# Output stage of a two-layer graph kernel: transposes into two sets of PSUM banks, done half by half ahead of the sums, and h formed ahead of the softplus

## The chip, the cores and the metric

One core of one Trainium2 chip runs the whole program. The metric is the device time in microseconds (us) of one execution; lower is better.

## What is computed

Two graph layers over N = 100000 nodes with D = 64 features and E = 25000 edges. The second layer ends in what this change touches: a weighted batch norm over the nodes of the summed messages, a softplus, and the residual.

```python
h = jnp.maximum(_layernorm(x, axis=-1), 0.0)
x = x + _L1_gnn_ref(h, edge_attr_64, edge_index_t, node_vec, edge_weight, ...)

# inside _L1_gnn_ref
nbr_sumed = jnp.zeros((N_atoms, AF), ...).at[nbr_fea_idx[:, 0]].add(msg)
nbr_sumed = weighted_bn(nbr_sumed, weights, g2, b2)
return jax.nn.softplus(atom_in_fea + nbr_sumed)      # atom_in_fea is h
```

So for every node row: out = x + softplus(h + a * nsum + c), where a and c are one number per feature, known only once the moments of all rows are summed.

## The kernel before

The program runs through its stages one after the other on all engines (edges of layer 0, nodes of layer 0, edges of layer 1, moments, output). Each engine has its own instruction stream; semaphores order them. The output stage is the last one. It works on 49 chunks of 2048 rows, a chunk being a tile of 128 partitions by 16 rows by 64 features (128x1024 f32, 512 KB). Chunk numbers g in the stage are turns: among the first 20 turns, the even ones take a chunk whose `nsum` rows already lie in SBUF (`kept`, ten chunks), so they load no `nsum`. After turn 19 every turn loads both inputs. Turns 22 to 45 run in a hardware loop (`Fori`), the others are written out.

Every tile named `cin`, `sin`, `aff`, `oh`, `oabs`, `oexp`, `ol`, `ox1`, `osp`, `oo` is a piece of one SBUF tensor, which the profile calls `big`; most exist twice (b = g % 2). One turn goes so:

- SP queue: `load_c` (L1546) brings the centred x of turn g+2 from `centred_table` into `cin[b]`, once `x1` and `h` of turn g have let go of that buffer; `load_n` (L1552) brings the `nsum` rows of turn g+3, once the transposes of turn g+1 are done; `store` (L1556) writes `oo` of turn g-1.
- TensorE: `turn` transposes the nsum rows, 8 pieces of 128x128, into PSUM banks 0 and 1 (L1666). `back` waits for ScalarE's `affine`, transposes back 4 pieces into a sum bank `zb[b][q]` (L1675), waits for `oh`, and adds h by a product with the identity, 512 columns (L1680); q = 0 and 1 are the two halves of a chunk.
- ScalarE, in period g: `affine(g+1, 0)` (L1629, reads the bank that `turn` filled), `magnitude(g, 0)` and `(g, 1)` (L1636), `affine(g+1, 1)`, then an exponential (L1647) and a logarithm (L1650) over the whole chunk.
- VectorE, in period g: `softplus(g-1)` (L1600, two halves, one input in PSUM and one in SBUF), `h(g+1)` (L1592, both inputs in SBUF), `total(g-1)` (L1610, both inputs in SBUF).
- GpSimd: `x1(g)` (L1584) adds the mean back to `cin` (both inputs in SBUF). It waits for `total(g-2)`, which frees its buffer `ox1[b]`.

Of the kernel before, what the change touches and what calls it, by code (L numbers as in the profile page):

```python
# [8 lines left out]
ALU = mybir.AluOpType  # L9
ACT = mybir.ActivationFunctionType  # L10
X = mybir.AxisListType.X

P = 128
# [20 lines left out]
def known(n):  # L34

    return isinstance(n, int)


def await_(eng, s, n):

    if not known(n) or n > 0:
        eng.wait_ge(s, n)
# [13 lines left out]
def build(nc, x, gat, key_cols, key_src, key_dst, ea32_t, ea64_t, edge_w, edge_w_cols, node_w, weights, out):  # L56
# [7 lines left out]
    with ctx:  # L64
        def sb(name, shape, dt=F32):
            return ctx.enter_context(nc.sbuf_tensor(name, shape, dt))

        def sem(name):
            return ctx.enter_context(nc.semaphore(name))

        bank = [ctx.enter_context(nc.psum_tensor(f"bank{i}", [P, 512], F32)) for i in range(8)]


        ident = sb("ident", [P, P])
# [68 lines left out]
        def area(i, shape=(J, D)):  # L143
            n = shape[0] * shape[1]
            return big[:, i * J * D:i * J * D + n].rearrange("p (a b) -> p a b", b=shape[1])
# [493 lines left out]
        def has(g):  # L639

            return not known(g) or 0 <= g <= LAST
# [755 lines left out]
        HJ = J // 2  # L1397
# [98 lines left out]
        s_oturn = sem("s_oturn")  # L1496
        s_oaff = sem("s_oaff")
# [6 lines left out]
        s_osp = sem("s_osp")  # L1504
# [5 lines left out]
        aff = [area(4, (HJ, D)), area(5, (HJ, D))]  # L1510
# [3 lines left out]
        ol = [area(12), area(13)]  # L1514
# [2 lines left out]
        oo = [area(18), area(19)]  # L1517
        half = lambda ap, q: ap[:, q * HJ:q * HJ + HJ, :]
        zb = [[bank[2 + 2 * b + q] for q in range(2)] for b in range(2)]
        pairs = HJ // 2  # L1520

        def kept(g):

            return known(g) and g < 2 * KEPT and g % 2 == 0

        def chunk_of(g):

            if not known(g) or g >= 2 * KEPT:
                return g - KEPT
            return FIRST_KEPT + g // 2 if kept(g) else g // 2  # L1530

        def turns(eng, period):

            for g in range(2 * KEPT + 2):
                period(g // 2, g % 2, g)
            with eng.Fori(KEPT + 1, CHUNKS // 2 - 1) as u:
                for b in range(2):
                    period(u, b, u * 2 + b)
            for g in range(CHUNKS - 3, CHUNKS):
                period(g // 2, g % 2, g)  # L1540
# [47 lines left out]
        def output_vector(dve):  # L1588
            def h(u, b, g):
                dve.wait_ge(s_oc[b], 16 * (u + 1))  # L1590
                await_(dve, s_oz, 2 * (g - 1))
                nc.vector.scalar_tensor_tensor(out=oh[b], in0=cin[b], scalar=0.0, in1=bcj(r1[:, bass.ds(chunk_of(g) * J, J)]),  # L1592
                                               op0=ALU.max, op1=ALU.mult).then_inc(s_oh, 1)

            def softplus(b, g):

                dve.wait_ge(s_olog, g + 1)
                await_(dve, s_oo, g - 1)
                for q in range(2):
                    ins = nc.vector.scalar_tensor_tensor(  # L1600
                        out=half(osp[b], q), in0=zb[b][q][:, :].rearrange("p (j d) -> p j d", d=D), scalar=0.0,
                        in1=half(ol[b], q), op0=ALU.max, op1=ALU.add)
                ins.then_inc(s_osp, 1)

            def total(u, b, g):
                dve.wait_ge(s_osp, g + 1)
                dve.wait_ge(s_ox1, g + 1)

                await_(dve, s_ost[b], 16 * u)
                nc.vector.tensor_tensor(oo[b], osp[b], ox1[b], ALU.add).then_inc(s_oo, 1)  # L1610

            def period(u, b, g):
                if has(g - 1):
                    softplus(1 - b, g - 1)
                if has(g + 1):
                    h(u + b, 1 - b, g + 1)
                if has(g - 1):
                    total(u - 1 + b, 1 - b, g - 1)

            h(0, 0, 0)  # L1620
            turns(dve, period)
            softplus(0, LAST)
            total(CHUNKS // 2, 0, LAST)

        def output_scalar(act):
            def affine(g, q):
                act.wait_ge(s_oturn, 2 * g + q + 1)
                await_(act, s_oback, 2 * (g - 1) + q + 1)
                nc.scalar.activation(aff[q].rearrange("p j d -> p (j d)"), bank[q][:, :], ACT.Identity,  # L1629
                                     bias=coef[:, 1:2], scale=coef[:, 0:1]).then_inc(s_oaff, 1)  # L1630

            def magnitude(b, g, q):
                act.wait_ge(s_oz, 2 * g + q + 1)
                if q == 0:
                    await_(act, s_oexp, g)
                nc.scalar.activation(half(oabs, q), zb[b][q][:, :].rearrange("p (j d) -> p j d", d=D), ACT.Abs).then_inc(s_oabs, 1)  # L1636

            def period(u, b, g):
                if has(g + 1):
                    affine(g + 1, 0)  # L1640
                magnitude(b, g, 0)
                magnitude(b, g, 1)
                if has(g + 1):
                    affine(g + 1, 1)
                act.wait_ge(s_oabs, 2 * (g + 1))
                await_(act, s_olog, g)
                nc.scalar.activation(oexp, oabs, ACT.Exp, scale=-1.0).then_inc(s_oexp, 1)  # L1647
                act.wait_ge(s_oexp, g + 1)
                await_(act, s_osp, g - 1)
                nc.scalar.activation(ol[b], oexp, ACT.Ln, bias=1.0).then_inc(s_olog, 1)  # L1650

            act.wait_ge(s_vcols, 1)
            affine(0, 0)
            affine(0, 1)
            turns(act, period)

        def output_tensor(pe):
            def turn(u, b, g):
                rows = kept_in[g // 2] if kept(g) else sin[b]
                if not kept(g):  # L1660
                    pe.wait_ge(s_on[b], 16 * (u + 1 - (1 - b) * KEPT))
                for q in range(2):
                    await_(pe, s_oaff, 2 * (g - 1) + q + 1)
                    for i in range(pairs):
                        j = q * HJ + 2 * i
                        ins = nc.tensor.transpose(bank[q][:, P * i:P * i + P],  # L1666
                                                  rows[:, j:j + 2, :].rearrange("p a d -> p (a d)"), ident[:, :])
                    ins.then_inc(s_oturn, 1)

            def back(b, g, q):  # L1670
                pe.wait_ge(s_oaff, 2 * g + q + 1)
                if q == 0:
                    await_(pe, s_osp, g - 1)
                for i in range(pairs):
                    ins = nc.tensor.matmul(zb[b][q][:, P * i:P * i + P],  # L1675
                                           aff[q][:, 2 * i:2 * i + 2, :].rearrange("p a d -> p (a d)"), ident[:, :],
                                           is_transpose=True, start=i == 0, stop=False, skip_group_check=True)
                ins.then_inc(s_oback, 1)
                pe.wait_ge(s_oh, g + 1)
                nc.tensor.matmul(zb[b][q][:, :], ident[:, :], half(oh[b], q).rearrange("p j d -> p (j d)"),  # L1680
                                 start=False, stop=True, skip_group_check=True).then_inc(s_oz, 1)

            def period(u, b, g):
                if has(g + 1):
                    back(1 - b, g + 1, 0)
                    back(1 - b, g + 1, 1)
                if has(g + 2):
                    turn(u + 1, b, g + 2)

            turn(0, 0, 0)  # L1690
            back(0, 0, 0)
            back(0, 0, 1)
            turn(0, 1, 1)
            turns(pe, period)


        with nc.Block() as block:
# [31 lines left out]
            @block.scalar  # L1729
            def _(act):  # L1730
                setup_scalar(act)
                edges0_scalar(act)
                nodes0_scalar(act)
                edges1_scalar(act)
                norm1_scalar(act)
                gates_scalar(act)
                moments_scalar(act)
                output_scalar(act)

            @block.tensor  # L1740
            def _(pe):
                setup_tensor(pe)
                edges0_tensor(pe)
                nodes0_tensor(pe)
                edges1_tensor(pe)
                gates_tensor(pe)
                moments_tensor(pe)
                output_tensor(pe)
# [55 lines left out]
```

## Time and profile before

| | |
|---|---|
| median of 3 runs | 2696.07 us (2691.16 to 2701.44) |
| profiled execution | 2704.36 us, of which the span is 2702.6 us |
| busy over the whole span | PE 58%, DVE 60%, ACT 39%, POOL 66% |
| DMA moved | 328.45 MB, mean 122 GB/s |
| output stage | from about 2440 us to the end |

The span is what the profiler sees between the first and the last instruction. PE is TensorE, DVE VectorE, ACT ScalarE, POOL GpSimd, SP the queue that issues the plain loads and stores. The whole-span shares mix stages with different limits; only the last 260 us are touched by the change, so only rows of that stretch bear on it, with two rows of an earlier stage for one mechanism.

### The profile page before, as it was taken

To read this page: it belongs to the slowest core of one execution; us is meant where nothing else is said; L and a number is where in the kernel's file an instruction comes from. 1 tells how busy PE (TensorE), PEld (TensorE's weight loads), DVE (VectorE), ACT (ScalarE), POOL (GpSimd) and SP (SyncE) were. 2 spreads that over 40 slices of the span, in tenths; PEclk is the share of its full clock that TensorE was granted. 3 is DMA by queue.
4 is the path that set the end of the run, shared out by engine and by line. 5 is a ranking of instruction groups with operands and counts; after the bars stand their busy time and mean duration, and the time that the engine had idled before them with its cause. 6 is when DMAs were issued, how large, how long until landed. Compare 5 with 4: busy or idle time off the path is not lost.

```text
span 2702.6 us, 38148 instructions
## 1 busy us (share of the span) xinstructions
PE 1578.7 (58%) x9414; PEld 988.8 (37%) x9414; DVE 1624.2 (60%) x4399; ACT 1063.4 (39%) x2015; POOL 1773.5 (66%) x1333
## 2 busy tenths in 40 slices
PE   3622444344444299999944545554455555597776
PEld 2311222222222177777721221221244444224443
DVE  4522334333433389999957777777777777216666
ACT  2211122122212178888821111111334443358877
POOL 6677877777777556666657777777388888403333
PEclk9555555555555599999965555555556656699999
DMA  8733333333333356666633333333244444576887
GB/s 293 242 80 53 60 73 73 73 60 73 73 73 77 57 160 183 182 184 187 180 83 86 82 82 83 85 82 82 51 48 50 48 51 48 144 276 222 283 281 255
DMA packets 289364, 328.45 MB, mean 122 GB/s; under 512 B 196848, under 2 KB 198096, under 8 KB 289328
## 3 DMA queue, kind: packets, MB, share of 16 engines
q1 hardware_dynamic: 207792, 289.23, 34.2%
q0 software_dynamic: 81536, 38.81, 13.8%
q8 instruction: 14, 0.23, 0.0%
q14 instruction: 22, 0.18, 0.0%
HBM read 212.00 MB, written 115.91 MB: 121 GB/s over the span
## 4 chain that ended last, share of the span: by engine, by line
PE 31%; DVE 10%; issue 8%; DMA 6%; POOL 5%; ACT 4%; DVEq 1%; POOLq 0%; ACTq 0%; SPq 0%
PE bank L840 6%; PE bank L847 6%; DMA nsum_table<-gtot,sidx 5%; POOL nsum_table L1178 4%; PE bank L1075 4%; PE bank L1076 3%; PE bank L834 3%; PE bank L1472 3%; DVE same L984 2%; PE bank L1067 2%; PE bank L1680 2%; DVE same L980 1%; DVE gh L990 1%; ACT ght L1042 1%; DMA big<-centred_table 1%
## 5 line engine op out<-in xcount | busy, mean ns | idle before, releaser
L933 POOL DMA_INDIRECT gx<-centred_table,gidx x392 | 403.3, 1029 | 147.9 <-issue 116.7
L352 POOL DMA_INDIRECT gx<-x,gidx x392 | 387.3, 988 | 137.8 <-issue 104.9
L1178 POOL DMA_INDIRECT nsum_table<-gtot,sidx x196 | 318.2, 1624 | 109.5 <-ACT gtot L1283 56.2
L368 POOL DMA_INDIRECT agg_table<-gtot,sidx x196 | 316.0, 1612 | 88.9 <-issue 72.9
L569 PE MATMUL bank<-ident,gh 128*128 128x128 f32 x196 | 54.6, 434 | 413.5 <-DVE gh L470 413.5
L444 DVE COPY wsrc<-gx 128x4 f32 (+1 forms) x49 | 10.5, 213 | 443.0 <-DMA gx<-x,gidx 442.9
L1584 POOL TENSOR_TENSOR big<-big,m 128x1024 f32<-128x1024 f32 x49 | 93.2, 1903 | 267.4 <-DVE big L1610 162.4
L847 PEld LDWEIGHTS bank<-w_upd,big 128*128 128x128 f32 x1568 | 206.3, 192 | 93.9 <-issue 88.3
L840 PE MATMUL bank<-big,w_upd 128*128 128x512 f32 x392 | 202.6, 599 | 4.4 <-ACT big L782 4.4
L1067 PE MATMUL bank<-ident,gh 128*128 128x128 f32 x196 | 54.6, 434 | 254.7 <-DVE gh L990 254.7
L675 POOL TENSOR_TENSOR big<-big 128x1024 f32<-128x1024 f32 x49 | 93.9, 1916 | 164.7 <-DVE big L705 164.7
L847 PE MATMUL bank<-w_upd,big 128*128 128x65 f32 x1568 | 196.8, 269 | 0.0
L569 PEld LDWEIGHTS bank<-ident,gh 128*128 128x128 f32 x196 | 35.0, 217 | 421.9 <-DVE gh L470 421.9
L680 POOL TENSOR_TENSOR big<-big,b_upd 128x1024 f32<-128x1024 f32 x49 | 162.2, 3310 | 4.0 <-DVE big L733 3.9
L1338 PE MATMUL bank<-wsrc,gmsg 128*128 (+1 forms) x196 | 44.6, 332 | 179.6 <-DVE gparts L1232 179.6
L786 ACT ACTIVATE big<-bank,b_upd 128x512 f32<-128x512 f32 x196 | 134.8, 688 | 33.9 <-PE bank L840 30.9
L834 PE MATMUL bank<-ident,big 128*128 128x128 f32 x784 | 120.0, 276 | 23.0 <-DMA big<-agg_table 23.0
L782 ACT COPY big<-bank 128x512 f32<-128x512 f32 x196 | 113.8, 581 | 40.5 <-PE bank L834 40.5
L1067 PEld LDWEIGHTS bank<-ident,gh 128*128 128x128 f32 x196 | 35.0, 217 | 258.8 <-DVE gh L990 238.8
L1354 PEld LDWEIGHTS bank<-gparts,same 128*128 128x128 bf16 x2340 | 125.3, 129 | 0.7 <-issue 0.7
L1354 PE MATMUL bank<-gparts,same 128*128 128x64 bf16 x2340 | 124.0, 234 | 0.6 <-ACT gtot L1283 0.6
L1680 PE MATMUL bank<-big,ident 128*128 128x512 f32 x196 | 110.6, 648 | 17.7 <-DVE big L1592 16.9
(186 smaller groups left out, 4167.1 us busy)
## 6 DMA issues: line engine op xcount, KB each, us to landing
big<-nsum_table SPq DMA_DIRECT2D x82, 512.0 KB, 4.8
big<-x SPq DMA_DIRECT2D x49, 520.0 KB, 4.0
agg_table<-big SPq DMA_DIRECT2D x49, 512.0 KB, 4.4
nsum_table<-big SPq DMA_DIRECT2D x49, 512.0 KB, 4.2
big<-agg_table SPq DMA_DIRECT2D x49, 512.0 KB, 5.3
centred_table<-big SPq DMA_DIRECT2D x49, 512.0 KB, 2.9
big<-centred_table SPq DMA_DIRECT2D x49, 512.0 KB, 4.5
out<-big SPq DMA_DIRECT2D x49, 512.0 KB, 3.8
```

What stands on the lines that cost most here:

```text
L352: pool.indirect_dma_start(gx[:, b, k, :], None, x, bass.IndirectOffsetOnAxis(gidx[:, b, k:k + 1], 0)).then_inc(s_gx[b], 16)
L368: pool.indirect_dma_start(agg, bass.IndirectOffsetOnAxis(sidx[:, b, k:k + 1], 0), gtot[:, b, k, :], None, compute_op=ALU.add).then_inc(s_s ...
L680: nc.gpsimd.tensor_tensor(c0b[b], c0[b], bcd(b_upd2[:, 0:D]), ALU.add).then_inc(s_ncb, 1)
L786: nc.scalar.activation(hids[q % 2], bank[2 + q % 2][:, :].rearrange("p (a b) -> p a b", b=P), ACT.Relu, bias=b_upd1[:, :]).then_inc(s_nhid, 1)
L834: ins = nc.tensor.transpose(bank[q % 2][:, P * j:P * j + P], ha[b][:, 4 * q + j, :], ident[:, :])
L840: nc.tensor.matmul(bank[2 + q % 2][:, :], w_upd1[:, :], hts[q % 2].rearrange("p a b -> p (a b)"), start=True, stop=True).then_inc(s_nm1, 1)
L847: ins = nc.tensor.matmul(bank[4 + q][:, (D + 1) * j:(D + 1) * (j + 1)], hids[q % 2][:, j, :], w_upd2[:, :], start=True, stop=True)
L933: pool.indirect_dma_start(gx[:, b, k, 0:D], None, ctab, bass.IndirectOffsetOnAxis(gidx[:, b, k:k + 1], 0)).then_inc(s_ex[b], 16)
L1067: ins = nc.tensor.transpose(bank[0][:, P * j:P * j + P], gh[:, 2 * j:2 * j + 2, :].rearrange("p a d -> p (a d)"), ident[:, :])
L1178: pool.indirect_dma_start(nsum, bass.IndirectOffsetOnAxis(psidx[:, slot, k:k + 1], 0), ptot[:, slot, k, :], None, compute_op=ALU.add).then ...
L1354: ins = nc.tensor.matmul(bank[3][:, D * (2 * h + i):D * (2 * h + i) + D], same[:, b, t, HALF * h + P * i:HALF * h + P * i + P], msgs, star ...
L1680: nc.tensor.matmul(zb[b][q][:, :], ident[:, :], half(oh[b], q).rearrange("p j d -> p (j d)"), start=False, stop=True, skip_group_check=Tru ...
```

## The change

In the output stage alone:

- the transposes of even turns go to banks 0 and 1, of odd turns to banks 6 and 7 (`tb`), so that a turn waits for the `affine` of two turns before;
- TensorE's period is now `turn(g+2, 0)`, `back(g+1, 0)`, `turn(g+2, 1)`, `back(g+1, 1)`, where it was both halves of `back(g+1)` and then all of `turn(g+2)`;
- VectorE's period is now `h(g+1)`, `softplus(g-1)`, `total(g-1)`;
- `softplus` signals `s_osp` after each half, and `back` waits for its own half.

```diff
+        tb = [[bank[q] for q in range(2)], [bank[6 + q] for q in range(2)]]
...
                 for q in range(2):
-                    ins = nc.vector.scalar_tensor_tensor(
+                    nc.vector.scalar_tensor_tensor(
                         out=half(osp[b], q), in0=zb[b][q][:, :].rearrange("p (j d) -> p j d", d=D), scalar=0.0,
-                        in1=half(ol[b], q), op0=ALU.max, op1=ALU.add)
-                ins.then_inc(s_osp, 1)
+                        in1=half(ol[b], q), op0=ALU.max, op1=ALU.add).then_inc(s_osp, 1)
...
             def period(u, b, g):
-                if has(g - 1):
-                    softplus(1 - b, g - 1)
                 if has(g + 1):
                     h(u + b, 1 - b, g + 1)
                 if has(g - 1):
+                    softplus(1 - b, g - 1)
                     total(u - 1 + b, 1 - b, g - 1)
...
-                if q == 0:
-                    await_(pe, s_osp, g - 1)
+                await_(pe, s_osp, 2 * (g - 2) + q + 1)
...
             def period(u, b, g):
-                if has(g + 1):
-                    back(1 - b, g + 1, 0)
-                    back(1 - b, g + 1, 1)
-                if has(g + 2):
-                    turn(u + 1, b, g + 2)
-
-            turn(0, 0, 0)
-            back(0, 0, 0)
-            back(0, 0, 1)
-            turn(0, 1, 1)
+                for q in range(2):
+                    if has(g + 2):
+                        turn(u + 1, b, g + 2, q)
+                    if has(g + 1):
+                        back(1 - b, g + 1, q)
+
+            for q in range(2):
+                turn(0, 0, 0, q)
+            for q in range(2):
+                back(0, 0, q)
+                turn(0, 1, 1, q)
```

VectorE's stream in the written-out turns, two periods; `big` alone is an SBUF tile, bank2 to bank5 are the sum banks. Before (L1600 softplus, L1592 h, L1610 total):

```order
L1600 SCALAR_TENSOR_TENSOR big<-bank4,big 128x512
L1600 SCALAR_TENSOR_TENSOR big<-bank5,big 128x512
L1592 SCALAR_TENSOR_TENSOR big<-big,r1 128x1024
L1610 TENSOR_TENSOR big<-big 128x1024
L1600 SCALAR_TENSOR_TENSOR big<-bank2,big 128x512
L1600 SCALAR_TENSOR_TENSOR big<-bank3,big 128x512
```

and with the change (L1593 h, L1601 softplus, L1610 total):

```order
L1593 SCALAR_TENSOR_TENSOR big<-big,r1 128x1024
L1601 SCALAR_TENSOR_TENSOR big<-bank4,big 128x512
L1601 SCALAR_TENSOR_TENSOR big<-bank5,big 128x512
L1610 TENSOR_TENSOR big<-big 128x1024
L1593 SCALAR_TENSOR_TENSOR big<-big,r1 128x1024
L1601 SCALAR_TENSOR_TENSOR big<-bank2,big 128x512
```

What moved: h now follows the total of the period before directly, with no softplus between them, and softplus stands behind h.

TensorE's stream in the written-out turns; L1666 is `turn`, L1675 the transposes back, L1680 the product that adds h. Before:

```order
L1666 MATMUL bank0<-ident,big 128x128 x4
L1666 MATMUL bank1<-ident,big 128x128 x4
L1675 MATMUL bank4<-ident,big 128x128 x4
L1680 MATMUL bank4<-big,ident 128x512
L1675 MATMUL bank5<-ident,big 128x128 x4
L1680 MATMUL bank5<-big,ident 128x512
```

and with the change (L1664 turn, L1672 transposes back, L1677 the product):

```order
L1664 MATMUL bank0<-ident,big 128x128 x4
L1672 MATMUL bank4<-ident,big 128x128 x4
L1677 MATMUL bank4<-big,ident 128x512
L1664 MATMUL bank1<-ident,big 128x128 x4
L1672 MATMUL bank5<-ident,big 128x128 x4
L1677 MATMUL bank5<-big,ident 128x512
L1664 MATMUL bank6<-ident,big 128x128 x4
```

What moved: each half of the transposes stands ahead of one half of the sums, for the turn after the one that is summed, and the sets alternate between banks 0, 1 and 6, 7.

## Rows read from the trace of the kernel before

**Rows 1.** Busy time by engine: 17 turns up to the twentieth h, then 29 turns.

```profile
2446.64:2530.04 83.40, 66.88 (x340) 40.58 (x340) 60.48 (x69) 74.29 (x102) 32.08 (x17) 1.00 0.74 262
2530.04:2690.11 160.07, 122.37 (x581) 73.54 (x580) 105.54 (x117) 128.61 (x177) 55.45 (x30) 0.95 0.81 283
```

The columns: the stretch, its length, busy us with counts of PE, PEld, DVE, ACT and POOL, then the granted TensorE clock, the DMA share and GB/s.

**Rows 2.** The chain that ended last, two turns of the loop: start, us, what.

```profile
2557.97 0.68 DVE big L1600
2558.65 1.14 DVE big L1592
2559.84 1.12 PE bank L1680 x2
...
2561.40 0.86 PE bank L1680 x2
2562.26 0.45 PE bank L1666 x4
...
2563.50 1.08 ACT big L1636 x2
2564.57 0.67 ACT big L1629
2565.24 0.95 ACT big L1647
...
2566.30 1.07 ACT big L1650
...
2568.09 0.68 DVE big L1600
```

**Rows 3.** The same chain where it turns through a load.

```profile
2579.93 1.23 DVE big L1610
2581.41 1.92 POOL big L1584
2583.50 6.92 DMA big<-centred_table
2590.66 1.24 DVE big L1592
```

**Rows 4.** Timeline in the written-out turns: total, x1, load of c.

```profile
2467.49 1.22 DVE L1610 TENSOR_TENSOR big<-big 128x1024 f32<-128x1024 f32 x1
...
2468.88 1.90 POOL L1584 TENSOR_TENSOR big<-big,m 128x1024 f32<-128x1024 f32 x1 [3.49 <-DVE big L1610]
...
2470.81 0.33 SPq L1546 DMA_DIRECT2D big<-centred_table  x1
```

**Rows 5.** DMA issues from 2446 to 2530 us: median us to landing.

```profile
big<-centred_table SPq DMA_DIRECT2D x16, 512.0 KB, 4.2
```

**Rows 6.** DMA issues from 2530.1 to 2684 us.

```profile
big<-centred_table SPq DMA_DIRECT2D x28, 512.0 KB, 5.4
big<-nsum_table SPq DMA_DIRECT2D x28, 512.0 KB, 5.5
```

**Rows 7.** The loads of line 1546 over the whole stage.

```profile
DMA to landing us min/median/max: 3.4/4.5/6.9
```

**Rows 8.** Timeline around 2661 us: x1 on POOL, h and total on DVE.

```profile
2660.01 1.90 POOL L1584 TENSOR_TENSOR big<-big,m 128x1024 f32<-128x1024 f32 x1 [5.14 <-DVE big L1610]
...
2661.16 1.83 DVE L1592 SCALAR_TENSOR_TENSOR big<-big,r 128x1024 f32<-128x1024 f32 x1 [0.21 <-DMA big<-centred_table]
...
2662.92 1.21 DVE L1610 TENSOR_TENSOR big<-big 128x1024 f32<-128x1024 f32 x1
```

**Rows 9.** Durations (ns, min/median/max) of lines 1592, 1600, and 716 in nodes0.

```profile
L1592 DVE SCALAR_TENSOR_TENSOR big<-big,r x49: 1215/1217/1835, 2435.3 to 2690.1; 128x1024 f32<-128x1024 f32 x49
...
L1600 DVE SCALAR_TENSOR_TENSOR big<-bank,big x98: 679/682/694, 2445.4 to 2697.3; 128x512 f32<-128x512 f32 x98
...
L716 DVE SCALAR_TENSOR_TENSOR big<-big x49: 1226/2139/3398, 937.8 to 1352.7; 128x1024 f32<-128x1024 f32 x49
```

**Rows 10.** Timeline at the stage's start: the first softplus and the first total.

```profile
2445.43 1.29 DVE L1600 SCALAR_TENSOR_TENSOR big<-bank,big 128x512 f32<-128x512 f32 x2 [7.73 <-ACT big L1650]
...
2447.77 1.22 DVE L1610 TENSOR_TENSOR big<-big 128x1024 f32<-128x1024 f32 x1
```

More of the change, by code:

```diff
@@ L1599, in softplus @@
                 for q in range(2):
-                    ins = nc.vector.scalar_tensor_tensor(
+                    nc.vector.scalar_tensor_tensor(
                         out=half(osp[b], q), in0=zb[b][q][:, :].rearrange("p (j d) -> p j d", d=D), scalar=0.0,
-                        in1=half(ol[b], q), op0=ALU.max, op1=ALU.add)
-                ins.then_inc(s_osp, 1)
+                        in1=half(ol[b], q), op0=ALU.max, op1=ALU.add).then_inc(s_osp, 1)
             def total(u, b, g):
-                dve.wait_ge(s_osp, g + 1)
+                dve.wait_ge(s_osp, 2 * g + 2)
                 dve.wait_ge(s_ox1, g + 1)
@@ L1625, in output_scalar, with affine @@
         def output_scalar(act):
-            def affine(g, q):
+            def affine(b, g, q):
                 act.wait_ge(s_oturn, 2 * g + q + 1)
                 await_(act, s_oback, 2 * (g - 1) + q + 1)
-                nc.scalar.activation(aff[q].rearrange("p j d -> p (j d)"), bank[q][:, :], ACT.Identity,
+                nc.scalar.activation(aff[q].rearrange("p j d -> p (j d)"), tb[b][q][:, :], ACT.Identity,
                                      bias=coef[:, 1:2], scale=coef[:, 0:1]).then_inc(s_oaff, 1)
@@ L1639, in period @@
                 if has(g + 1):
-                    affine(g + 1, 0)
+                    affine(1 - b, g + 1, 0)
                 magnitude(b, g, 0)
@@ L1643, in period @@
                 if has(g + 1):
-                    affine(g + 1, 1)
+                    affine(1 - b, g + 1, 1)
                 act.wait_ge(s_oabs, 2 * (g + 1))
@@ L1648, in period, with turn @@
                 act.wait_ge(s_oexp, g + 1)
-                await_(act, s_osp, g - 1)
+                await_(act, s_osp, 2 * (g - 1))
                 nc.scalar.activation(ol[b], oexp, ACT.Ln, bias=1.0).then_inc(s_olog, 1)
             act.wait_ge(s_vcols, 1)
-            affine(0, 0)
-            affine(0, 1)
+            affine(0, 0, 0)
+            affine(0, 0, 1)
             turns(act, period)
         def output_tensor(pe):
-            def turn(u, b, g):
+            def turn(u, b, g, q):
                 rows = kept_in[g // 2] if kept(g) else sin[b]
@@ L1661, in turn @@
                     pe.wait_ge(s_on[b], 16 * (u + 1 - (1 - b) * KEPT))
[L1662 to L1668, printed above, removed]
+                await_(pe, s_oaff, 2 * (g - 2) + q + 1)
+                for i in range(pairs):
+                    j = q * HJ + 2 * i
+                    ins = nc.tensor.transpose(tb[b][q][:, P * i:P * i + P],
+                                              rows[:, j:j + 2, :].rearrange("p a d -> p (a d)"), ident[:, :])
+                ins.then_inc(s_oturn, 1)
             def back(b, g, q):
                 pe.wait_ge(s_oaff, 2 * g + q + 1)
-                if q == 0:
-                    await_(pe, s_osp, g - 1)
+                await_(pe, s_osp, 2 * (g - 2) + q + 1)
                 for i in range(pairs):
```

## Prediction

> **What bounds the stage now.** I read the busy time by stretch first, then the chain of waits, then the timeline around the places where the chain changes its path, then the landing times of the loads. The stage has 49 chunks. From the third h to the twentieth (17 turns, 83.40 us, stage A, where every second turn loads no nsum) the period is 4.91 us; from there to the last h (29 turns, stage B, 160.07 us) it is 5.52 us [rows 1]. No engine is full: ACT, the busiest, has 128.61 of 160.07 us; its DMA share is 0.81. So this is a stage of loops of waits, and the question is which loop closes last.
>
> The reader should see two loops in the chain. *The compute loop* [rows 2]: softplus starts at 2557.97, then h, the two products on PE, the next turn's transposes, affine and magnitudes on ACT, exp, log, and the next softplus at 2568.09. That is 10.12 us for two chunks, 5.06 a chunk. Inside it lie one softplus half (0.68) ahead of h, and the transposes, which ACT's affine waits for. *The c loop* [rows 3]: total starts at 2579.93, x1 on POOL 1.48 later, the load of c is issued 2.09 after that, takes D to land (6.92 here), h starts 0.24 later (2590.66; the profile counts all but that in the 6.92), and the next total of that parity 1.14 behind h (the h step of [rows 2]). For two chunks that is 1.48 + 2.09 + 0.24 + 1.14 + D = 4.95 + D in the loop. In the written-out turns the steps are 1.39 and 1.93 [rows 4], with no 0.24: 4.46 + D. It passes 10.12 only when D is over 5.2. D runs from 3.4 to 6.9 [rows 7], so quiet pairs follow the compute loop and slow ones the c loop, and that mixture is the 5.52.
>
> **The change, part by part.** *Banks and half-wise transposes.* No instruction is added: 8 transposes, 8 back, 2 products a chunk, as before. The extra PSUM set lets turn(g+2) stand ahead of back(g+1), so ACT's affine no longer waits behind both sums. With h ahead of softplus too, the compute loop becomes: log end, 0.1 to 0.7 (the longer one in the loop, where registers are stepped first), softplus half 0.68, transposes back about 0.6, product 0.96, four transposes 0.45, transposes back 0.44, last product with its end about 1.0, 0.1, second magnitude 0.5, affine 0.67, exp with its start-up 1.1, log 1.07: 7.7 to 8.3 us for two chunks, about 4 a chunk [rows 2] (the halves are split from its rows, the short gaps estimated). Then ACT's own work is next: affine 0.67 and magnitudes 1.08 once each plus a second affine 0.67, exp 1.1, log 1.07, close to 4.5 with the starts, at most; I use 4.4 to 4.5. If nothing else bound, that would be the gain.
>
> *h ahead of softplus.* This lengthens the c loop. total(g) now comes after h(g+2) *and* softplus(g): one softplus pair (1.2, twice 0.68 less the overlap) joins the loop. It becomes 6.15 + D in the loop and 5.66 + D in the written-out turns. With the D that the trace shows, median 4.2 in A [rows 5], that is 9.86 for two, 4.93 a chunk: no better than the 4.91 of today. In B the median is 5.4 [rows 6] and the middle of the bounds 3.4 and 6.9 is 5.15 [rows 7]; by 5.1, 11.25 for two, 5.62 a chunk, against 5.52. So the stall at the transposes goes, and what is late next is the load of c, which already closes the slow pairs.
>
> *A second cost of the same move: h beside x1.* Today softplus stands between total and h, and x1, which starts 1.4 to 1.5 after total's start and takes 1.90, is over when h begins; the median of the 49 h is 1.217. Where c came late and h began while x1 ran, h did not run: h at 2661.16 took 1.83, and the next DVE instruction started at 2662.92, which is 1.01 after the end of x1 (2661.91) [rows 8]. That is the longest of them. softplus, with one input in PSUM, shows nothing of it (679 to 694 ns), while the same form of operation as h beside POOL's adds in the node stage takes 2.14 at the median [rows 9]. So an h with both inputs in SBUF that starts within x1 advances only when x1 has ended. After the change c lands just there: with a period of 5.5, c of turn g+1 lands at 1.39 + 1.93 + 4.2 - 5.5 = 2.0 after the start of total(g-2), and x1(g) runs from 1.39 to 3.29. Then a chunk takes 1.39 + 1.90 (x1) + 1.01 + 1.2 (softplus) = 5.50 in the written-out turns, and 1.48 + 1.90 + 1.01 + 1.2 = 5.59 in the loop. That is a floor for one chunk, whatever D below about 5.1.
>
> The Trainium skill, SBUF — State Buffer, section "Who interferes with whom", says that a DVE instruction with two SBUF inputs and a GpSimd instruction that reads SBUF exclude each other, and that the one that issues second blocks until the first is done. By that rule the whole h would follow x1 (1.13 in place of 1.01), 0.1 a chunk more, 5 us over the stage; the trace agrees on the blocking and has the smaller number.
>
> The floor isn't always reached. If c lands before x1 starts (D under about 3.5), h goes first and x1 is held instead: a short turn of 3.5 to 3.6, whose x1 ends 1.1 late, and a long one behind it of about 6.9; together 10.4, 5.2 a chunk. A mixture is likely in A, where the median D is 4.2 and the least 3.4. I take 5.35 for A: (5.35 - 4.91) x 17 = **+7.5 us**. In B the floor is 5.59 and the c loop at the median D is (6.15 + 5.4) / 2 = 5.78; I take 5.70: (5.70 - 5.52) x 29 = **+5.2 us**.
>
> *The first turns.* The first total starts at 2447.77, behind softplus at 2445.43 and the h of turn 2 [rows 10]. Now that h is done while the log still runs (1.1), and ACT gets its first affine from half a turn, about 1.1 sooner: **-2.2 us**. The last turns only swap h and softplus, which moves the last total against the one before last by 0.1; nothing.
>
> *What costs nothing.* Back now waits for softplus half 0 behind h: its transposes may start 1.85 after h's start. A turn's wait for nsum now stands ahead of back: n is issued right behind c (an issue takes 0.33 [rows 4]) and lands as long after it (5.5 against 5.4 [rows 6]), so 0.4 or more behind c. Either way the first product starts up to 2.9 after h where 1.2 is usual. The cover is the compute loop's slack: log is ready 2.9 + 6.5 = 9.4 after h (10.0 in the loop), softplus of that turn comes 11 + 1.1 after it. If n came over 2.1 later than that, PE would pass it on one to one. The loads keep their count and queue; the store isn't held by them. Signalling by halves adds one semaphore step on an instruction that has one anyway.
>
> **Sum.** +7.5 + 5.2 - 2.2 = +10.5 us, on the profiled execution's 2704.36, which stands 8.3 above the median; nothing in these terms depends on that difference, so 2696.07 + 10.5 = **2706.6 us**. The measurement can tell 0.5%, 13.5 us, so this is on the near side of slower: 2709.5 would be over it.
>
> **Rivals.**
> 1. *h beside x1 binds, as forecast.* Own range: A 5.2 and B 5.55 give +4.9 + 0.9 - 2.2 = +3.6; A 5.50 and B 5.85 give +10 + 9.6 - 2.2 = +17.4: 2699.7 to 2713.5. Chance 0.60, of which somewhat under half over 2709.5.
> 2. *Only the c loop binds* (h usually finds x1 done). A 4.93, B 5.62: +0.3 + 2.9 - 2.2, about 2697. For it: B's median D is over 5.1. Against: A's D. Chance 0.12.
> 3. *The loads spread and D falls (faster).* D feeds back: a loop that waits issues later into an emptier queue. D could come near its lower bound, 3.8 in A (halfway from 3.4 to 4.2) and 3.9 in B (from 3.4 to 4.5), and h go ahead of x1. (5.66 + 3.8) / 2 = 4.73, (6.15 + 3.9) / 2 = 5.03: -3.1 - 14.2 - 2.2 = -19.5, 2677. It decides from a mean D below about 4.2 in B. Against: the DMA share of 0.81 would be 0.89 at that period [rows 1]. Chance 0.10.
> 4. *The change does all that the compute loop allows*, ACT's 4.4 a chunk in A and the DMA's own work, 0.81 x 5.52 = 4.49, in B: -8.7 - 29.9 - 2.2, 2655. It would need D under 3 in both. Chance 0.06.
> 5. *D grows (clearly slower).* Three transfers in flight all the time, D near 6.1 and more: B 6.1, A 5.5: +16.8 + 10 - 2.2 = +24.7, 2721. Chance 0.12.
>
> **Numbers.** Slower by over 0.5%: 0.12 and 0.27 of case 1, 0.39. Faster: 0.10 + 0.06. Within: the rest, 0.45. The range goes from 2683 to 2722: cases 3 and 4 and the tail of 5 lie outside, near 0.2.
>
> **What would show it.** Right: h in the changed profile takes on average 1.5 to 2.1 where it took 1.22, with the next DVE instruction 1.0 after the end of x1; ACT waits for PE no longer at its first affine; the chain of the stage runs over total, x1, the load of c, h and softplus, and hardly over PE; the period is 5.2 to 5.5 in A. Wrong: h stays at 1.22 while the period falls (case 3), or the chain runs through ACT back to back (case 4), or through the nsum load and PE's transposes.

## The result, and the profile after the change

The changed kernel takes 2711.91 us (median of 6 runs, 2710.24 to 2714.83), the kernel before 2695.44 us (6 runs, 2691.16 to 2701.44): ratio 1.0061, 95% interval 1.0047 to 1.0074, so 13 to 20 us slower. The forecast was 2706.6 with 2683 to 2722 around it.

The profiled execution of the changed kernel has a span of 2709.9 us. The stage's first h starts at 2433.06, so the stage took 276.8 us where it took 267.3. Measured from total to total (start of the first, of the 18th, of the 47th of the 49):

| us | before | after | forecast of the difference |
|---|---|---|---|
| first h to first total | 12.43 | 10.81 | -2.2 |
| stage A, 17 turns | 83.54 (4.91 each) | 90.77 (5.34 each) | +7.5 |
| stage B, 29 turns | 159.94 (5.52 each) | 162.50 (5.60 each) | +5.2 |
| 47th total to the end | 11.35 | 12.76 | 0 |
| the whole stage | 267.3 | 276.8 (+9.6) | +10.5 |

The pair of profiled executions differs by less than the medians do: that of before ran 9 us over its median, that of after on it. So these two traces may understate the change; where the 9 us lie, in stage B or ahead of the stage, they don't show.

Busy time of the same two stretches by h (third to twentieth, twentieth to last; columns as in [rows 1]), after:

```profile
2439.29:2532.18 92.89, 71.98 (x364) 47.31 (x361) 64.91 (x69) 80.33 (x111) 39.25 (x17) 0.93 0.69 243
2532.18:2694.18 162.00, 122.05 (x580) 78.74 (x580) 127.23 (x116) 126.58 (x172) 60.91 (x29) 0.89 0.77 280
```

Against [rows 1], in the second stretch DVE is busy 127.2 us instead of 105.5 and POOL 60.9 instead of 55.5, though VectorE executes 116 instructions there instead of 117 and POOL 29 instead of 30. The DMA share fell from 0.81 to 0.77. An engine that grows busier on the same work is one to look at first. The durations, ns min/median/max, of h and of x1 after, which answer to [rows 9]:

```profile
L1593 DVE SCALAR_TENSOR_TENSOR big<-big,r x49: 1215/1226/2977, 2433.1 to 2694.2; 128x1024 f32<-128x1024 f32 x49
```

```profile
L1585 POOL TENSOR_TENSOR big<-big,m x49: 1893/1901/2941, 2429.2 to 2698.5; 128x1024 f32<-128x1024 f32 x49
```

The median hides it: 17 of the h are over 1.3 us and reach 2.98, and beside 15 of the others x1 takes 2.7 to 2.9. The means show it (1652 and 2173 ns here, 1254 and 1903 before; from 2430 us to the end, columns: line, engine, operation, count, then busy us and mean ns, then idle time before it by what ended it):

```profile
L1585 POOL TENSOR_TENSOR big<-big,m 128x1024 f32<-128x1024 f32 x49 | 106.5, 2173 | 262.8 <-DVE big L1610 133.4 <-DMA big<-centred_table 106.7 <-issue 22.6
L1593 DVE SCALAR_TENSOR_TENSOR big<-big,r 128x1024 f32<-128x1024 f32 x49 | 80.9, 1652 | 58.5 <-DMA big<-centred_table 54.0 <-PE bank L1677 3.9
```

Two stretches of the timeline after the change show the two ways in which they meet. In stage A, h first (columns: start, us, engine, line, what, and the idle time before it):

```profile
2468.95 1.22 DVE L1593 SCALAR_TENSOR_TENSOR big<-big,r 128x1024 f32<-128x1024 f32 x1 [3.91 <-DMA big<-centred_table]
2470.09 1.28 DVE L1601 SCALAR_TENSOR_TENSOR big<-bank,big 128x512 f32<-128x512 f32 x2
2471.40 1.23 DVE L1610 TENSOR_TENSOR big<-big 128x1024 f32<-128x1024 f32 x1
2472.55 1.22 DVE L1593 SCALAR_TENSOR_TENSOR big<-big,r 128x1024 f32<-128x1024 f32 x1
2472.80 2.72 POOL L1585 TENSOR_TENSOR big<-big,m 128x1024 f32<-128x1024 f32 x1 [5.70 <-DVE big L1610]
2473.68 1.28 DVE L1601 SCALAR_TENSOR_TENSOR big<-bank,big 128x512 f32<-128x512 f32 x2
2474.99 1.61 DVE L1610 TENSOR_TENSOR big<-big 128x1024 f32<-128x1024 f32 x1
2475.55 0.33 SPq L1547 DMA_DIRECT2D big<-centred_table  x1
...
2479.18 1.23 DVE L1593 SCALAR_TENSOR_TENSOR big<-big,r 128x1024 f32<-128x1024 f32 x1 [2.58 <-DMA big<-centred_table]
```

The h at 2472.55 started 0.25 ahead of x1, ran its 1.22, and x1 took 2.72 instead of 1.90; the total behind it met the end of that x1 and took 1.61. The load of c is issued only at 2475.55. The steps from h to h are 3.60 and 6.63: the short and the long turn that the forecast named, mean 5.1, and this pattern runs through most of stage A. In stage B, x1 first:

```profile
2557.77 1.90 POOL L1585 TENSOR_TENSOR big<-big,m 128x1024 f32<-128x1024 f32 x1 [3.90 <-DVE big L1610]
2557.79 2.97 DVE L1593 SCALAR_TENSOR_TENSOR big<-big,r 128x1024 f32<-128x1024 f32 x1 [0.28 <-DMA big<-centred_table]
2559.70 0.34 SPq L1547 DMA_DIRECT2D big<-centred_table  x1
2560.68 1.27 DVE L1601 SCALAR_TENSOR_TENSOR big<-bank,big 128x512 f32<-128x512 f32 x2
2562.08 1.22 DVE L1610 TENSOR_TENSOR big<-big 128x1024 f32<-128x1024 f32 x1
2563.57 1.90 POOL L1585 TENSOR_TENSOR big<-big,m 128x1024 f32<-128x1024 f32 x1 [3.90 <-DMA big<-centred_table]
2563.63 2.93 DVE L1593 SCALAR_TENSOR_TENSOR big<-big,r 128x1024 f32<-128x1024 f32 x1 [0.32 <-DMA big<-centred_table]
```

h starts 0.02 behind x1 and takes 2.97; softplus starts at 2560.68, 1.01 after the end of x1 at 2559.67, the number of [rows 8]. The turn is 5.84 from h to h.

What was waited for in the stage, after (engine, line, releaser: us in all, times, longest), and the one wait of the kernel before that the change meant to remove:

```profile
POOL big L1585 <- DVE big L1610: 133.4, 30, 12.3
DVE big L1593 <- DMA big<-centred_table: 54.0, 32, 3.9
PEld bank L1664 <- DMA big<-nsum_table: 46.3, 20, 5.4
...
DVE big L1601 <- ACT big L1649: 6.6, 5, 2.5
```

```profile
ACT big L1629 <- PE bank L1666: 41.8, 24, 5.3
```

ScalarE's wait for the transposes at its affine, 41.8 us, is mostly gone: the affines wait 16.1 us for TensorE in all now. Softplus hardly waits for the logarithm (6.6 us, 78.8 before). In their place VectorE waits 54.0 us for c (7.9 before), ScalarE's magnitudes 35.6 us for the sums, and TensorE for nsum (46.3 us before a weight load and 33.8 before a product). The loads themselves land sooner than in [rows 6]; after, stage B:

```profile
big<-centred_table SPq DMA_DIRECT2D x27, 512.0 KB, 3.6
big<-nsum_table SPq DMA_DIRECT2D x27, 512.0 KB, 5.0
```

The chain that ended last, by line, from 2440 to 2700 us after the change:

```profile
by line: DMA big<-centred_table 32.8%; issue 20.3%; DVE big L1601 12.4%; POOL big L1585 10.3%; DVE big L1610 5.7%; DMA big<-nsum_table 4.0%; PE bank L1677 3.0%; DVE big L1593 2.4%; PE bank L1672 1.7%; ACT big L1646 1.5%; PE bank L1664 1.3%;
```

It runs over the load of c, x1, softplus and total, with 6% on TensorE. "issue" is time in which nothing shown was waited for; the blocked part of an h is counted there.

One thing that the forecast doesn't name also changed: TensorE's granted clock, the mean of a stretch as a share of the higher of its two levels, fell from 1.00 to 0.92 in A and from 0.95 to 0.90 in B. From 2675 to 2680 us it was 0.50, the lower level, and the two products of a turn on the chain took 1.71 us where 0.86 is usual. Adding up such excess over the TensorE pieces of the chain (against 0.45 for four transposes and 0.86 or 1.12 for two products, as in [rows 2]), I estimate 6 us after the change and 7 us before it. So the lower clock lengthens both chains about alike and isn't seen as the cause of the difference; no run holds the clock fixed, so this stays an estimate.

### The profile page after: what moved, and what is told of

It reads as the page before. It is cut to its first block, busy times and chain, and to the rows that moved or that the text cites. A ratio compares the mean times of both kernels' runs of the same rounds, so it can differ in the third digit from the quotient of the medians.

```text
span 2709.9 us, 38232 instructions
## 1 busy us (share of the span) xinstructions
PE 1562.8 (58%) x9414; PEld 988.2 (36%) x9414; DVE 1648.9 (61%) x4399; ACT 1062.8 (39%) x2015; POOL 1785.9 (66%) x1333
## 4 chain that ended last, share of the span: by engine, by line
PE 30%; DVE 10%; issue 9%; DMA 9%; POOL 6%; ACT 2%; DVEq 1%; POOLq 0%; SPq 0%; ACTq 0%
PE bank L840 6%; PE bank L847 6%; DMA nsum_table<-gtot,sidx 5%; POOL nsum_table L1178 4%; PE bank L1075 4%; PE bank L1076 4%; PE bank L1472 3%; PE bank L834 3%; DMA big<-centred_table 3%; DVE same L984 2%; PE bank L1067 2%; DVE same L980 1%; DVE gh L990 1%; DVE big L1601 1%; ACT ght L1042 1%
## 5 line engine op out<-in xcount | busy, mean ns | idle before, releaser
L1585 POOL TENSOR_TENSOR big<-big,m 128x1024 f32<-128x1024 f32 x49 | 106.5, 2173 | 262.8 <-DVE big L1610 133.4
L1075 PE MATMUL bank<-ght,w_gate 128*128 128x512 f32 x98 | 100.9, 1133 | 33.3 <-ACT ght L1042 33.3
```

Source lines behind the costliest of these rows:

```text
L1075: nc.tensor.matmul(bank[1][:, :], w_gate[:, :], ght[:, :], start=True, stop=False)
```

## The experiments

Ratios are to the kernel before on the same chip, with their 95% intervals. The kernel before has medians of 2694.0, 2698.9 and 2700.8 us in the three groups, so ratios are compared, not times. A and B are us a turn, from total to total in each profiled execution. Of the runs that differ from the kernel before on TensorE, the changed kernel and e1 have two sets of banks for the transposes, the others one; all of them have softplus signal by halves.

| run | VectorE order | TensorE order | r1 in | x1 buffers | ratio | interval | A | B |
|---|---|---|---|---|---|---|---|---|
| changed kernel | h first | transposes first, by halves | SBUF | 2 | 1.0061 | 1.0047 to 1.0074 | 5.34 | 5.60 |
| e1 | softplus first | transposes first, by halves | SBUF | 2 | 0.9975 | 0.9962 to 0.9987 | 4.77 | 5.40 |
| e2 | h first | as before | SBUF | 2 | 1.0064 | 1.0046 to 1.0083 | 5.35 | 5.71 |
| e3 | h first | as before | PSUM | 2 | 0.9996 | 0.9986 to 1.0007 | 4.78 | 5.35 |
| e4 | softplus first | as before | PSUM | 2 | 1.0002 | 0.9990 to 1.0015 | 4.90 | 5.42 |
| e5 | softplus first | sums first, by halves | PSUM | 2 | 0.9959 | 0.9946 to 0.9972 | 4.46 | 5.16 |
| e6 | h first | sums first, by halves | PSUM | 2 | 0.9975 | 0.9963 to 0.9988 | 4.78 | 5.16 |
| e7 | h first | transposes first, by halves | PSUM | 2 | 0.9982 | 0.9973 to 0.9991 | 4.79 | 5.30 |
| e8 | softplus first | sums first, by halves | PSUM | 3 | 0.9893 | 0.9879 to 0.9907 | 4.37 | 4.82 |
| e9 | h first | transposes first, by halves | PSUM | 3 | 0.9930 | 0.9910 to 0.9949 | 4.51 | 4.87 |
| e11 | softplus first | sums first, by halves | SBUF | 2 | 0.9964 | 0.9954 to 0.9975 | 4.60 | 5.29 |
| e12 | softplus first | sums first, by halves | SBUF | 3 | 0.9964 | 0.9951 to 0.9977 | 4.68 | 5.12 |

**e1: the changed kernel with the old order on VectorE.**

```diff
             def period(u, b, g):
+                if has(g - 1):
+                    softplus(1 - b, g - 1)
                 if has(g + 1):
                     h(u + b, 1 - b, g + 1)
                 if has(g - 1):
-                    softplus(1 - b, g - 1)
                     total(u - 1 + b, 1 - b, g - 1)
```

> The changed kernel with VectorE's old order (softplus, h, total); banks, half-wise transposes and signals as changed. If the order of h is what costs, as forecast, the stall at the transposes is gone and the c loop is back at 4.46 + D (A) and 4.95 + D (B) for two chunks: A about 4.5 to 4.6 us a chunk, B 5.1 to 5.2, so 12 to 18 us below the kernel before, about 2680. If instead the new bank sets and the transposes ahead of the sums cost (TensorE waits for nsum ahead of back), this is no faster than before: 2695 or more.

0.9975, about 7 us faster than before: the rest of the change is a gain and not a cost, but half of what I expected. Among its waits are these; the wait for nsum now stands ahead of the sums, and the nsum load is the largest part of the chain from 2440 us on:

```profile
PE bank L1665 <- DMA big<-nsum_table: 46.6, 28, 4.5
...
PEld bank L1665 <- DMA big<-nsum_table: 37.2, 19, 4.3
ACT big L1636 <- PE bank L1678: 20.4, 22, 2.2
```

```profile
by line: DMA big<-nsum_table 20.4%; issue 14.1%; PE bank L1678 9.2%; DMA big<-centred_table 7.6%; POOL big L1585 7.3%; ACT big L1647 6.5%; DVE big L1610 5.2%; PE bank L1665 4.9%; ACT big L1650 4.6%; PE bank L1673 4.3%; DVE big L1601 3.1%; A
```

**e2: the kernel before with h first, nothing else.**

```diff
             def period(u, b, g):
-                if has(g - 1):
-                    softplus(1 - b, g - 1)
                 if has(g + 1):
                     h(u + b, 1 - b, g + 1)
                 if has(g - 1):
+                    softplus(1 - b, g - 1)
                     total(u - 1 + b, 1 - b, g - 1)
```

> The kernel before with h ahead of softplus and nothing else of the change. If the order of h is the whole cost, this is as slow as the changed kernel, 2708 to 2716, with h held by x1 or x1 by h in most turns. If TensorE's new order shares the cost, it lies nearer to 2696.

1.0064 against 1.0061: the order of h alone is enough for the whole slowdown. The groups of h and x1 in its stage:

```profile
L1584 POOL TENSOR_TENSOR big<-big,m 128x1024 f32<-128x1024 f32 x48 | 102.0, 2125 | 265.3 <-DVE big L1610 120.9 <-DMA big<-centred_table 113.4 <-issue 30.9
...
L1592 DVE SCALAR_TENSOR_TENSOR big<-big,r 128x1024 f32<-128x1024 f32 x49 | 83.6, 1708 | 53.6 <-DMA big<-centred_table 48.1 <-PE bank L1679 5.1 <-issue 0.2
```

**e3: e2 with r1 read from PSUM.** The kernel before leaves banks 6 and 7 unused in this stage; r1 is copied there once, by three instructions at the start of the stage (two of them shown).

```diff
-                ... in0=cin[b], scalar=0.0, in1=bcj(r1[:, bass.ds(chunk_of(g) * J, J)]),
+                ... in0=cin[b], scalar=0.0, in1=bcj(scale_of(g)),
...
+            nc.vector.tensor_copy(bank[6][:, :], r1[:, MID * J:MID * J + 512]).then_inc(s_rp, 1)
+            nc.vector.tensor_copy(bank[7][:, 0:MID * J], r1[:, 0:MID * J]).then_inc(s_rp, 1)
...
```

> As the run with only h first, but the factor r1 is copied once into two free PSUM banks, so that h has one SBUF input. If h and x1 exclude each other because both read SBUF, h stays near 1.25 us and x1 at 1.90 in all turns, only the c loop is left, and it is 7 to 12 us faster than the run with h first alone (2698 to 2704). If the length of the c loop is the whole cost and the blocking is hidden in it, it is the same within 3 us.

0.9996 against e2's 1.0064: 18 us, more than the 7 to 12 that I gave. Only the memory that one small input is read from has changed. The same groups, and the timeline at one place where h and x1 run side by side:

```profile
L1584 POOL TENSOR_TENSOR big<-big,m 128x1024 f32<-128x1024 f32 x48 | 91.3, 1902 | 163.0 <-DVE big L1625 129.7 <-DMA big<-centred_table 19.9 <-issue 13.4
...
L1607 DVE SCALAR_TENSOR_TENSOR big<-big,bank 128x1024 f32<-128x1024 f32 x49 | 59.7, 1221 | 61.2 <-DMA big<-centred_table 51.6 <-PE bank L1694 9.3
```

```profile
2459.53 1.91 POOL L1584 TENSOR_TENSOR big<-big,m 128x1024 f32<-128x1024 f32 x1 [3.52 <-DVE big L1625]
2459.63 1.22 DVE L1607 SCALAR_TENSOR_TENSOR big<-big,bank 128x1024 f32<-128x1024 f32 x1 [0.26 <-DMA big<-centred_table]
```

h begins 0.10 after x1, the situation that gave 2.97 above, and takes 1.22. Mean h goes from 1.71 to 1.22, mean x1 from 2.13 to 1.90.

**e4: the kernel before with r1 in PSUM, the control.**

> The kernel before with r1 in PSUM alone, as a control. Only five h in 49 met x1, so by either theory within 3 us of the kernel before; if reading a broadcast factor from PSUM itself costs, h gets longer in every turn and it is 2 to 5 us slower.

1.0002: reading r1 from PSUM is worth nothing measurable by itself, since only 5 of 49 h meet x1 in the kernel before. So e3's 18 us belong to the meeting, with whatever follows from it: the granted clock too is back at 1.00 and 0.96 in e3, where e2 has 0.92 and 0.92.

**e5 and e6: sums first, by halves.** One set of banks is enough when half q of `turn` follows half q of `back`, which leaves banks 6 and 7 for r1. From the changed kernel, TensorE's order becomes:

```diff
             def period(u, b, g):
                 for q in range(2):
+                    if has(g + 1):
+                        back(1 - b, g + 1, q)
                     if has(g + 2):
                         turn(u + 1, b, g + 2, q)
-                    if has(g + 1):
-                        back(1 - b, g + 1, q)
```

> Softplus ahead of h (the old order of VectorE), r1 in PSUM, one set of banks, TensorE by halves but with the sums first: back 0, turn 0, back 1, turn 1. Against the run with softplus first, TensorE no longer waits for nsum (84 us of waits there, 21% of the chain) ahead of the sums. If that wait is what kept that run from its 12 to 18 us, this one is 5 to 10 us faster than it, about 2680. If the DMA itself bounds stage B at about 5.3 us a chunk, it stays within 3 us of it, 2686 to 2691.

> As the run with the sums ahead, but h ahead of softplus. With h and x1 free of each other by r1 in PSUM, only the longer c loop is left against the old order: 1.2 us more in each pair where c binds. By that, slower than the run with the sums ahead and softplus first by 3 to 12 us, and near the run with h first and r1 in PSUM (2694). If h's place is free once nothing blocks it, the two are equal.

e5 is at 0.9959 and e6 at 0.9975. In A, h first costs 0.32 us a turn (4.78 against 4.46), in B nothing that the two traces show. The intervals overlap: by the times h first costs 0 to about 9 us here, 4 at the medians. e5 against e1 changes three things at once (order on TensorE, banks, r1) and gains 4 us, with overlapping intervals and under the 5 to 10 that I gave; e11 takes r1 out of that comparison.

**e7: the changed kernel's two orders without the blocking.**

> The changed kernel's orders on VectorE and TensorE (h first; transposes ahead of the sums) with r1 in PSUM and one set of banks 0 and 1. If the blocking of h and x1 is the cost of the change, this is 15 to 19 us faster than the changed kernel, 2693 to 2697. If TensorE's wait for nsum ahead of the sums costs by itself, it is 3 us or more slower than the run with h first and the sums ahead.

0.9982 against the changed kernel's 1.0061: 21 us faster by the medians' ratios, where I expected 15 to 19. It differs from the changed kernel in where r1 lies and in that the transposes use one set of banks again. Against e6, the transposes ahead of the sums cost 0.14 us a turn in B and none in A in the traces; the intervals of the times overlap, so that this wait for nsum costs is not settled by them.

**e8: e5 with three buffers for x1.** x1(g) then waits for total(g-3), which is usually done by then, and so x1 can start when c has landed.

```diff
-        ox1 = [area(14), area(15)]
+        ox1 = [area(14), area(15), area(8)]
...
-                await_(pool, s_oo, g - 1)
+                await_(pool, s_oo, g - 2)
...
-                nc.gpsimd.tensor_tensor(ox1[b], cin[b], ...
+                nc.gpsimd.tensor_tensor(ox1[ring[0]], cin[b], ...
```

The loop over turns takes six at a time, so that `ring[0]`, the turn modulo 3, is a constant in it.

> As the run with the sums ahead and softplus first, with three buffers for x1, so that x1 waits for the total three turns back and the c loop loses x1 (about 3.4 us of each pair). If the c loop is what bounds, A goes to 4.4 to 4.6 and B to 4.7 to 5.0: 10 to 20 us faster, about 2668 to 2676. Against it: x1 now runs beside total, which has two SBUF inputs, and may hold it up to 1.9 us; then total's mean duration rises from 1.22 and the gain is less than half.

0.9893, 29 us below the kernel before and 18 below e5, though total does meet x1 now (below, at e12). The loop of six isn't what gains: e12 has it too and gains nothing over e11. Stage A is at 4.37 a turn, which is ScalarE's own work (busy 73.69 of its 74.23 us), and the DMA share of B is 0.91 (the stretch from 2525 to 2650 us, columns as in [rows 1]):

```profile
2525.00:2650.00 125.00, 100.30 (x512) 65.19 (x513) 105.91 (x104) 113.20 (x154) 48.80 (x26) 0.96 0.91 323
```

**e9: the changed kernel's orders with r1 in PSUM and three buffers.**

> The changed kernel's orders on VectorE and TensorE with r1 in PSUM, one set of banks and three buffers for x1. With the c loop shortened by x1, h's place ahead of softplus should cost little: 2670 to 2678, within 8 us of the run with softplus first and three buffers. If it is slower than that by over 10 us, h ahead of softplus (or nsum ahead of the sums) costs by another way than the c loop.

0.9930, slower than e8 by 0.0037, 10 us: past the 8 that I gave, and at the 10 from which on I would look for another cost of h's place. In the traces the difference is 0.15 us a turn in A and 0.05 in B, 4 us; the rest I can't place. It suggests that h first is not free even with the loop loosened, and the softplus-first version, with the sums ahead of the transposes, stays the better; e9 and e8 differ in both orders, so h's share of the 10 us isn't split off.

**e11 and e12: r1 back in SBUF, with two and with three buffers.**

> The kernel before with TensorE by halves, the sums first (back 0, turn 0, back 1, turn 1), softplus signalling by halves; r1 in SBUF as before, softplus ahead of h. Softplus stands between total and h, so x1 is mostly over when h begins: within 3 us of the same run with r1 in PSUM, 2684 to 2690. If at this shorter period x1 and h meet often, it is 5 us or more slower than that.

> The same with three buffers for x1, r1 still in SBUF. Now x1 starts as soon as c has landed and can meet h as well as total. By the blocking, h and total or x1 grow longer in most turns and it is 8 us or more slower than the run with three buffers and r1 in PSUM (2670), about 2680. If only total is met, it equals that run within 3 us.

e11 (0.9964) is level with e5 (0.9959), which differs from it by r1's memory alone: with softplus between total and h that hardly matters. Against e1 (0.9975), with r1 in SBUF too, it has the sums ahead of the transposes, and in the traces A at 4.60 where e1 has 4.77. e12 (0.9964) is 19 us behind e8 (0.9893), though it has the third buffer too: x1 no longer follows total, so it meets h and total freely. h and total in e12, then in e8:

```profile
L1598 DVE SCALAR_TENSOR_TENSOR big<-big,r 128x1024 f32<-128x1024 f32 x49 | 93.7, 1914 | 1.5 <-DMA big<-centred_table 1.5
L1615 DVE TENSOR_TENSOR big<-big 128x1024 f32<-128x1024 f32 x48 | 66.8, 1392 | 0.0
```

```profile
L1630 DVE TENSOR_TENSOR big<-big 128x1024 f32<-128x1024 f32 x49 | 77.7, 1585 | 0.1
...
L1613 DVE SCALAR_TENSOR_TENSOR big<-big,bank 128x1024 f32<-128x1024 f32 x49 | 59.4, 1213 | 8.8 <-DMA big<-centred_table 8.6 <-issue 0.2
```

With r1 in SBUF, the third buffer gains nothing over e11; with r1 in PSUM it gains 18 us over e5. The total of e8 still pays (1.59 against 1.22), which is what a next version could remove.

## Why the prediction was right

**The compute loop and the c loop.** Right. Most of the stall at the transposes went away, and the chain moved to the load of c, x1 and VectorE. e1 shows that without h's move the rest is a gain of 7 us; e6 against e5 shows h first without the blocking, 0.32 us a turn more in A. There the forecast had the c loop 1.2 longer for two chunks and the turn at 4.93; e6 has 4.78, with a median D of 3.6 in A for the 4.2 assumed.

**h beside x1.** Right in mechanism, and it is the larger part: e3 takes 18 us off e2 with nothing changed but r1's memory, and e3 is level with the kernel before. So the blocking is the whole net cost; what the longer c loop costs, and what the shorter compute loop and the earlier start bring, cancel. That is rival 2 measured by itself: the forecast gave it +1 us, e3 has -1 (interval -4 to +2), e7, the same with TensorE's new order, -5.

**Its size.** +10.5 was under the measured +16.5 (13 to 20). Within the two traces the sum came out: A +7.2 us for +7.5, B +2.6 for +5.2, the first turns -1.6 for -2.2, the last turns +1.4 for 0, together +9.6. What is missing to 16.5 comes from the execution of the kernel before, which ran 9 us over its median; that speaks against the forecast's sentence that nothing in its terms depends on that difference. e4 is level with the kernel before in time, its profiled execution is 1.8 over its median, and its stage takes 264.1 us where that of before took 267.3. Against e4 the terms are +7.4, +5.3, -1.4 and +1.4, together +12.7, and with the 1.8 about 14.5, an estimate that lies within the measured interval.

That term B is so close is partly luck. A blocked turn of the loop is longer than the forecast's 5.59: from total to total it took 5.79 (2556.29 to 2562.08), since softplus to total is 1.40 in the loop and 1.31 in the written-out turns, where the forecast had 1.2 for both. D was put at 5.4 and was 3.6, by which the c loop alone would give (6.15 + 3.6) / 2 = 4.9 a turn and not 5.78. The two errors pull in opposite directions, and the mixture of blocked turns and of pairs with h first came to 5.60 for the 5.70 taken.

The last turns were costed at nothing. In the trace of the changed kernel they ran with TensorE's granted clock at 0.63 (2696.6 to 2701.2 us; before, 1.00 from 2690 to 2694), and two products took 1.72 us where they took 1.02. After, then before:

```profile
2699.41 1.72 PE L1677 MATMUL bank<-big,ident 128*128 128x512 f32 x2
```

```profile
2692.78 1.02 PE L1680 MATMUL bank<-big,ident 128*128 128x512 f32 x2
```

That is enough for the 1.4; e2 shows 0.3, so whether the change brings it every time is open.

**Rivals 3 to 5.** D did fall, to 3.6 at the median in B from 5.4, as rival 3 had it (3.9 there), and it didn't help: a c that lands sooner lands inside x1 or ahead of it. Rival 5, which needed a D of 6.1, didn't come. Rival 4, ScalarE's work and the DMA's alone, had 4.4 in A and 4.49 in B; e8, with the blocking of h and the tie of x1 to the last total but one removed, reaches 4.37 in A and 4.82 in B. The change by itself was far from it.

**What I costed at nothing.** The wait for nsum ahead of the sums is seen in the trace of the changed kernel (80 us of waits in both forms), but its chain passes an nsum load in few places, 4.0% of it. In e1, where h is on time, the waits are 83.8 us and the chain lies on the nsum load for 20.4%; that is the likeliest reason that e1 gained half of what was expected, but the times of e1 and e11 do not separate it. Whether it costs the changed kernel anything is open too: e2, without it, is as slow.

**Who blocks whom.** The rule cited from the Trainium skill, SBUF — State Buffer, "Who interferes with whom" (a VectorE instruction with two SBUF inputs and a GpSimd instruction that reads SBUF exclude each other, the second blocks) is borne out by e3 and e12. The sizes are a little under a full wait in both directions: a blocked h lets the next instruction start 1.01 us after x1's end, where an unblocked h takes 1.13 to the next start, and an x1 that starts 0.25 behind h, with 0.97 of h still to run, takes 0.82 longer.

## What to carry to other kernels

Moving an instruction earlier in a stream changes who runs beside it. Before moving an elementwise operation with two SBUF inputs, look at which GpSimd operation the instruction between them had kept apart, and let one input come from PSUM if there is room: here that alone was worth 18 us, with h first. And when a wait is removed, follow the next loop round with its buffers: with softplus first, a third buffer on the one tile that tied GpSimd to VectorE gave 18 us (e8 against e5), but only with r1 in PSUM; with r1 in SBUF it gave nothing (e12 against e11).

## What the runs showed that I had not expected

- Blocking reached a third instruction: an x1 delayed by h runs on into the total behind it, which then takes 1.61 instead of 1.22 us, and the next x1, which waits for that total, can only start 0.4 us later. In the changed kernel 13 of 49 totals are over 1.3 us, in the kernel before none.
- Two changes that each look neutral bring much together: r1 in PSUM brings 0 to the kernel before (e4), the third buffer with r1 in SBUF 0 to e11 (e12); together they bring 19 us to e11 (e8).
- The DMA share came to 0.91 at 323 GB/s in e8, where the kernel before had 0.81 at 283; the longer landing times there (5.4 us for c at the median, as in [rows 6]) matter less, since the loop that waits for them has lost x1's wait for total and x1 itself, about 3.4 us by my estimate.
